# Moving the lookup picks of an attention-and-FFN layer between periods, and a reordered prologue

## The chip, the cores and the metric

One core of one Trainium2 chip runs the whole layer in one launch. The metric is the device time of that core in microseconds; three runs of the kernel before have a median of 978.82 us (975.13 to 981.93). The core has a tensor engine (PE), a vector engine (DVE), a scalar engine (ACT), a general engine (POOL) and a queue engine that only issues transfers (SP); ACT and POOL can issue transfers too.

## What is computed

A pre-norm transformer layer on x of 4 batches x 1024 rows x 256 columns in float32. First attention with 16 heads of 16 columns, with RMS-normalised queries and keys and a causal softmax; then a gated FFN of 688 inner columns whose three weight matrices are given as integer indices into a table of 16 numbers.

```python
x = x + _L0_attn_ref(_layernorm(x, axis=-1), w_qkv, b_qkv, q_ln_w, k_ln_w, w_out, b_out)
x = x + _L0_ffn_ref(_layernorm(x, axis=-1), lut, gate_idx, up_idx, down_idx)

def _ghost_linear(x, idx, lut):
    w = lut[idx]
    return jnp.einsum('bsh,oh->bso', x, w)
```

## The kernel before, in words

The program is written out by hand, one instruction stream per engine, with semaphores between them. It has a prologue, four attention bodies (one per batch), and then the FFN over 512-row chunks.

**Prologue.** x of batch 0 and the projection weights are loaded, x is normalised (statistics on DVE, inverse roots on POOL, the result `xn` on DVE), PE transposes and projects it to queries, keys and values, and the queries and keys go through DRAM into the stacked tiles `qs` and `ks`. The rows of `ks` that carry a constant are written by a memset on POOL; `steps_made` tells SP that it is done. The bias row is cut into three bfloat16 parts on DVE (`bias_cut`); SP waits for that before it issues the three bias rows, `w_out` and the table `lut`. DVE's product of the two norm weights (`lnw`, line 903) waits for three constants: the two norm weights and `lut`. The integer indices of the FFN weights (tile `wlook`, read as integers) are asked for on ACT's queue at the very start, cast and transposed into `idxT` after the projections.

**Attention bodies.** A body works through 4 groups of heads, each with 20 units (a block of 256 queries against a block of 128 keys; 80 units in all). Two units make a period, so a body has 40 periods. In each period PE computes the scores of units ahead, ACT takes their exponentials (line 725), and PE multiplies them with the values (line 1327). Beside that, PE computes the plain scores of later groups once more into three PSUM banks (`fill`, line 1164) and DVE takes row maxima from those banks (lines 864 and 868); PE may write a bank again only when DVE has read it. Further jobs are placed in fixed periods by `place_jobs`: normalising (`X`), projecting (`QK`, `R`, `T`) the rows of the next batch stand in periods 4 to 22, one row tile every two periods from `FIRST_X` = 4 on; `C`, `OT`, `OP` finish heads and rows, and `N` hands the maxima of the next group over in periods 7, 17, 27 and 37. The first three bodies have a next batch (`nxt`), the last has none.

**The lookup.** The weights of the FFN are looked up during the first three bodies. One step is a pick on DVE (line 1046: `picked` = `lut[j]` where `idxT` equals j, for 484 columns) and an add on POOL (line 589: `wlook` += `picked`). There are 16 table entries x 3 column chunks = 48 steps a body, handed out to the periods by `lut_steps(p)`. `picked` has two buffers, so a pick waits for the add of the pick before last (`picked_free`). On DVE the picks stand last in a period, behind the maxima, jobs and the normalisation of the next row tile; on POOL the adds stand behind the root of the same period. ACT waits for the last add (`lut_done`) before it starts the last body.

Of the kernel before, what the change touches and what calls it, by code (L numbers as in the profile page):

```python
# [1 line left out]

# [3 lines left out]
F32 = mybir.dt.float32  # L6
# [11 lines left out]
LEAST = -3.0e38  # L18
LIFT = 256.0
STEP = 4096.0  # L20


class Tally:
# [22 lines left out]
def layer_kernel(nc, x, w_qkv, b_qkv, q_ln_w, k_ln_w, w_out, b_out, lut, gate_idx, up_idx, down_idx, out):  # L46
# [6 lines left out]
    RT = S // P  # L53
# [79 lines left out]
    NPER = NU // 2  # L133
# [14 lines left out]
    FIRST_X = 4  # L148
# [2 lines left out]

    def lut_steps(p):

        return 2 if p % NPER in (3, NPER - 2) else 1

    assert sum(lut_steps(p) for p in range(NP)) == NLUT * LUTB


# [59 lines left out]
    with ExitStack() as ctx:  # L218
        def sb(name, shape, dt=F32):
            return ctx.enter_context(nc.sbuf_tensor(name, shape, dt))  # L220

        def sem(name):
            return ctx.enter_context(nc.semaphore(name))
# [18 lines left out]
        xin = sb("xin", [P, RT, D])  # L242
# [34 lines left out]
        with ExitStack() as attention:  # L277
            def sba(name, shape, dt=F32):
                return attention.enter_context(nc.sbuf_tensor(name, shape, dt))
# [8 lines left out]
            ks_all = sba("ks", [P, NG, HP, S], F16)  # L288
# [30 lines left out]
                return k, RING[k]  # L319


        bias_in, consts_in, x_in = sem("bias_in"), sem("consts_in"), sem("x_in")
        weights_in, wout_in = sem("weights_in"), sem("wout_in")
        w_hi, w_cut = sem("w_hi"), sem("w_cut")
# [12 lines left out]
        p1_ready, steps_made, scale_ready = sem("p1_ready"), sem("steps_made"), sem("scale_ready")  # L337
# [24 lines left out]
        x_rows = x.rearrange("b (t p) d -> b p t d", p=P)  # L362
# [40 lines left out]
        @block.sync  # L403
        def _(sp):
            n = Tally(sp)
            sp.dma_start(xin[:, :, :], x_rows[0]).then_inc(x_in, 16)
            sp.dma_start(bias_row[:, 0:3 * D], b_qkv.partition_broadcast(3)).then_inc(bias_in, 16)
            sp.dma_start(bias_row[:, 3 * D:], b_out.partition_broadcast(3)).then_inc(bias_in, 16)
            sp.dma_start(w_stage, w_qkv.rearrange("(k p) n -> p k n", p=P)).then_inc(weights_in, 16)
# [118 lines left out]
        def _(pool):  # L528
# [19 lines left out]
            def roots_of_rows(m):  # L548

                pool.wait_ge(var_ready, n(var_ready))  # L550
                nc.gpsimd.tensor_tensor(rstd[:, 0:m], var[:, 0:m], minus_half[:, 0:m], ALU.pow).then_inc(rstd_ready, 1)  # L551
# [10 lines left out]
            nc.gpsimd.memset(vaug[:, :, :, :].rearrange("p t h c -> p (t h c)"), 0.0).then_inc(pool_self, 1)  # L562
            pool.wait_ge(pool_self, n(pool_self))
            nc.gpsimd.memset(vaug[:, :, :, HD:HD + 1], 1.0).then_inc(vaug_made, 1)
            roots_of_rows(RT)
            nc.gpsimd.memset(ks_all[:, :, :, :].rearrange("p g h s -> p (g h s)"), STEP).then_inc(steps_made, 1)
            for kind, t in STEPS:
                if kind == "QK":
                    roots_of_qk(t)
# [36 lines left out]
        def _(act):  # L606
# [31 lines left out]


            full = (OC - 1) * P  # L640
            for i, src in enumerate((gate_idx, up_idx)):
                act.dma_start(idx_gu[:, i, 0:OC - 1, :], src[0:full, :].rearrange("(c p) d -> p c d", p=P)).then_inc(idx_in, 16)
                act.dma_start(idx_gu[0:LAST, i, OC - 1, :], src[full:, :]).then_inc(idx_in, 16)
# [22 lines left out]
            for seq, (parts0, rows, to, _) in enumerate(IDX_BANKS):  # L666
                act.wait_ge(idx_bank, seq + 1)
                for p0 in parts0:
                    for c0, at, cols in to:
                        last = nc.scalar.copy(idxT[p0:p0 + rows, c0:c0 + cols],  # L670
                                              PROLOGUE[seq % 4].bitcast(BF16)[p0:p0 + rows, at:at + cols])
                last.then_inc(idx_bank_free, 1)
# [93 lines left out]
        def _(dve):  # L766
            n = Tally(dve)

            def own():

                nc.vector.engine_nop().then_inc(dve_self, 1)
                dve.wait_ge(dve_self, n(dve_self))
# [27 lines left out]
            def rows_var(m):  # L800

                own()
                for t in range(m):
                    nc.vector.bn_aggr(mv[:, t, :], stats[:, t, :])
                own()
                nc.vector.tensor_scalar(var[:, 0:m], mv[:, 0:m, 1], 1e-5, None, ALU.add).then_inc(var_ready, 1)  # L806
# [2 lines left out]

                return nc.vector.tensor_scalar(to, row, mv[:, t, 0:1], rstd[:, t:t + 1], ALU.subtract, ALU.mult)  # L810

            def batch_stats(i):

                if i == 0:
                    dve.wait_ge(x_in, n(x_in, 16))
                for t in (2 * i, 2 * i + 1):
                    nc.vector.bn_stats(stats[:, t, :], xin[:, t, :])
                if i == RT // 2 - 1:
                    rows_var(RT)
# [51 lines left out]
            def cut_maxima():  # L871
# [3 lines left out]
                own()  # L875
                nc.vector.tensor_scalar(mcut[:, 0, :], mrow[:, :], -1.0 / STEP, None, ALU.mult)
                own()
                nc.vector.scalar_tensor_tensor(out=mcut[:, 1, :], in0=mrow[:, :], scalar=-1.0 / STEP, in1=mcut[:, 0, :],
                                               op0=ALU.mult, op1=ALU.subtract).then_inc(mcut_ready, 1)
# [7 lines left out]

            dve.sem_inc(xn_free, 2)
            for i in range(RT // 2):
                batch_stats(i)  # L890
            dve.wait_ge(bias_in, 16 * 2)
            nc.vector.tensor_copy(bias_cut[:, 0, :], bias_row[:, :])
            own()
# [535 lines left out]
```

## Time and profile before

| What | Value |
|---|---|
| median of three runs | 978.82 us |
| profiled execution | 981.04 us, of which the span of the trace is 979.2 us |
| busy share of the span | PE 79%, DVE 76%, ACT 50%, POOL 25% |
| chain that ended last, by engine | DVE 43%, PE 41%, ACT 7%, POOL 0% |
| mean granted TensorE clock | 0.933 of full speed |

The span is counted from the first to the last instruction; the execution's own time is 1.84 us more. The prologue ends near 100 us, the three bodies with a next batch run to about 282, 452 and 636 us, the last one to about 760 us, and the FFN fills the rest. A busy share over the whole span mixes these; which engine sets the time is read from one stretch at a time.

### The profile page before, as it was taken

How to read it: one execution, taken by the hardware profiler on the slowest of the kernel's cores; microseconds unless marked ns; L12 is line 12 of the kernel's file. 1: busy time of each engine (PE TensorE's matmuls, PEld its weight loads, DVE VectorE, ACT ScalarE, POOL GpSimd, SP SyncE). 2: the span in 40 equal slices, each digit the busy share in tenths (PEclk: the TensorE clock that was granted, in tenths of full speed). 3: DMA queues.
4: the chain of work that ended last, by engine and by line, in shares of the span. 5: the costliest groups of instructions: out<-in, count | busy, mean ns of one | idle time of the engine just before them, and what ended most of it. 6: DMA issues, size and time to landing. Idle time of an engine off the chain costs nothing.

```text
span 979.2 us, 20068 instructions
## 1 busy us (share of the span) xinstructions
PE 775.6 (79%) x7366; PEld 484.8 (50%) x7366; DVE 740.4 (76%) x2227; ACT 485.7 (50%) x750; POOL 242.3 (25%) x237
## 2 busy tenths in 40 slices
PE   0734678787887878785888877798779899999998
PEld 0520444343454434343444434454335687888887
DVE  8528787889978788994888799768883466667675
ACT  1450366666655666663575666467788112121111
POOL 6220043435424433542343434300000000000000
PEclk9965599999999999998898999989999799999999
DMA  5032200002230000324001012230001011111100
GB/s 184 22 102 60 77 2 24 22 23 89 75 110 12 23 23 29 90 69 111 12 2 44 24 55 82 70 79 2 2 14 46 31 45 43 43 43 43 42 25 21
DMA packets 52999, 46.89 MB, mean 48 GB/s; under 512 B 7494, under 2 KB 46249, under 8 KB 52908
## 3 DMA queue, kind: packets, MB, share of 16 engines
q1 hardware_dynamic: 51196, 43.57, 14.8%
q10 hardware_dynamic: 1712, 2.11, 0.6%
q8 instruction: 57, 0.93, 0.4%
q14 instruction: 34, 0.28, 0.1%
HBM read 28.61 MB, written 16.78 MB: 46 GB/s over the span
## 4 chain that ended last, share of the span: by engine, by line
DVE 43%; PE 41%; ACT 7%; issue 5%; PEld 1%; POOL 0%; ACTq 0%; DVEq 0%; DMA 0%; PEldq 0%; SPq 0%; POOLq 0%
DVE maxj L864 14%; PE sc L1375 10%; DVE mfull L868 10%; PE ov L1327 6%; PE mx L1164 4%; DVE picked L1046 4%; PE sc L1191 3%; PE mx L1393 3%; ACT probs L725 3%; PE ms L1139 2%; DVE parts L849 2%; PE mx L1139 2%; PE ms L1164 2%; DVE xnT L1079 1%; PE sc L1186 1%
## 5 line engine op out<-in xcount | busy, mean ns | idle before, releaser
L725 ACT ACTIVATE probs<-sc,escale 128x1024 f32<-128x1024 f32 x320 | 321.9, 1032 | 122.7 <-PE sc L1191 113.0
L589 POOL TENSOR_TENSOR wlook<-wlook,picked 128x484 f32 (+1 forms) x144 | 177.3, 1237 | 296.9 <-DVE picked L1046 296.5
L864 DVE CUSTOM_DVE_ANT_0 maxj<-mx,causal 128x128 bf16<-128x128 f32 (+3 forms) x344 | 152.7, 484 | 18.1 <-PE mx L1164 9.9
L1327 PE MATMUL ov<-probs,vaug 128*32 128x256 f32 (+1 forms) x2560 | 165.7, 378 | 0.0
L1164 PE MATMUL mx<-ks,qs 48*128 48x512 f16 (+3 forms) x518 | 120.1, 351 | 49.9 <-DVE mdiag L864 23.6
L868 DVE TENSOR_REDUCE mfull<-mx 128x1 f32<-128x512 f32 x174 | 115.2, 684 | 32.6 <-PE mx L1164 20.4
L1191 PE MATMUL sc<-qs,ks 50*128 50x256 f16 (+1 forms) x1280 | 121.9, 269 | 18.5 <-issue 9.9
L1327 PEld LDWEIGHTS ov<-probs,vaug 128*32 128x32 f32 x2560 | 68.7, 112 | 69.9 <-issue 40.6
L1164 PE MATMUL ms<-ks,qs 48*128 48x512 f16 (+3 forms) x250 | 78.3, 355 | 25.8 <-DVE mdiag L864 10.3
L864 DVE CUSTOM_DVE_ANT_0 maxj<-ms,causal 128x384 bf16<-128x384 f32 (+3 forms) x168 | 77.5, 489 | 25.2 <-PE mx L1164 20.8
L551 POOL TENSOR_TENSOR rstd<-var,minus_half 128x4 f32<-128x4 f32 (+1 forms) x12 | 16.4, 1370 | 319.0 <-DVE var L806 319.0
L751 ACT ACTIVATE probs<-sc 128x512 f32<-128x512 f32 x40 | 23.9, 598 | 124.4 <-PE sc L1375 124.4
L1191 PEld LDWEIGHTS sc<-qs,ks 50*128 50x128 f16 x1280 | 50.0, 96 | 69.1 <-issue 41.8
L868 DVE TENSOR_REDUCE mfull<-ms 128x1 f32<-128x512 f32 x82 | 56.0, 684 | 25.1 <-PE mx L1164 24.4
L1164 PEld LDWEIGHTS mx<-ks,qs 48*128 48x128 f16 x518 | 38.0, 98 | 74.4 <-issue 37.1
L1375 PE MATMUL sc<-xTh,whi 128*128 128x512 f32 x176 | 70.1, 398 | 5.8 <-issue 2.5
L1375 PE MATMUL sc<-xTh,wlo 128*128 128x512 f32 x176 | 69.5, 395 | 0.0
L1375 PE MATMUL sc<-xTl,whi 128*128 128x512 f32 x176 | 69.5, 395 | 0.0
L1046 DVE TENSOR_SCALAR picked<-idxT,lut_sb 128x484 f32 (+1 forms) x144 | 65.0, 465 | 0.0
L1079 DVE TENSOR_TENSOR xnT<-probs,sc 128x512 f32<-128x512 f32 (+1 forms) x48 | 33.0, 688 | 42.0 <-ACT probs L751 41.6
L1393 PE MATMUL mx<-whi,hhi 128*128 128x256 f32 x192 | 55.9, 295 | 2.6 <-DVE hhi L1083 2.2
L1393 PE MATMUL mx<-wlo,hhi 128*128 128x256 f32 x192 | 53.1, 282 | 0.0
(208 smaller groups left out, 1440.6 us busy)
## 6 DMA issues: line engine op xcount, KB each, us to landing
parts_scratch<-parts SPq DMA_DIRECT2D x16, 512.0 KB, 3.2
qs<-parts_scratch SPq DMA_DIRECT2D x96, 64.0 KB, 2.3
ks<-parts_scratch SPq DMA_DIRECT2D x96, 64.0 KB, 2.3
xin<-in_L_attn_x_dram SPq DMA_DIRECT2D x4, 1024.0 KB, 7.2
xres<-in_L_attn_x_dram SPq DMA_DIRECT2D x32, 128.0 KB, 2.2
x_scratch<-x2t SPq DMA_DIRECT2D x32, 128.0 KB, 1.7
xin<-x_scratch SPq DMA_DIRECT2D x8, 512.0 KB, 3.9
out_dram<-x2t SPq DMA_DIRECT2D x32, 128.0 KB, 1.7
```

The source lines that it names most:

```text
L589: nc.gpsimd.tensor_tensor(w, w, picked[:, step % 2, 0:LW], ALU.add).then_inc(picked_free, 1)
L725: nc.scalar.activation(probs[:, u % NPROBS, :, 0:w], sc[:, u % 2, :, 0:w], ACT.Exp, scale=escale[:, 0:1]).then_inc(exp_done, 1)
L864: last = nc.vector.tensor_tensor_reduce(out=maxj[:, k, col:col + w], in0=src, in1=causal[:, BANK - w:], scale=1.0, scalar=LEAST, op0=ALU.a ...
L868: last = nc.vector.reduce_max(mfull[:, at], src, AX_X)
L1046: nc.vector.tensor_scalar(picked[:, step % 2, 0:LW], idxT[:, bass.ds((b * LUTB + i) * LW, LW)], float(j), lut_sb[:, j:j + 1], ALU.is_equal ...
L1079: nc.vector.tensor_tensor(hf[rows, oc % 2, :], silu[rows, oc % 2, :], up[rows, :], ALU.mult)
L1139: last = nc.tensor.matmul(m[:, 0:w], (xTh if xh else xTl)[:, t // TC, k, t % TC * P:(t % TC + 1) * P], (wqh if wh else wql)[:, k, c0:c0 + ...
L1164: last = nc.tensor.matmul(ms[par][:, col:col + w], qs[g][rows, hh, qt * P:(qt + 1) * P], ks[g][rows, hh, k0:k0 + w], start=True, stop=True)
L1191: last = nc.tensor.matmul(sc[:, u % 2, par * HP + hh, 0:w], ks[g][rows, hh, kt * P:(kt + 1) * P], qs[g][rows, hh, q0:q0 + w], start=not is ...
L1327: last = nc.tensor.matmul(ov[32 * h:32 * (h + 1), QC - w:QC], vaug[:, kt, g * GH + h, :], probs[:, u % NPROBS, h % 2 * HP + h // 2, 0:w], ...
L1375: last = nc.tensor.matmul(dst, weight(at(k, oc), P, wh), (xTh if xh else xTl)[:, c, k, :], start=i == 0, stop=i == len(terms) - 1)
L1393: last = nc.tensor.matmul(YB[i][:, 0:D], (hhi if hh else hlo)[:, oc, t * P:(t + 1) * P], weight(DOWN0 + oc * D, D, wh), start=oc == 0 and ...
```

## The change

The change does four things. `lut_steps` hands out the 48 steps of a body in another way: none in periods 5 to 18, one in periods 1, 2, 4 and 19, two in periods 0 and 3 and in each period from 20 on. Per body, periods 5 to 18 lose 17 steps, period 0 gains one, and periods 20 to 39 gain 16 (all but 23, 28, 33 and 38, which had two). In the prologue, x comes in four transfers of two row tiles each with a semaphore of its own; ACT's five index loads wait for the last of these and for the projection weights; and the memset of `ks` is written as 4-byte elements and stands ahead of the roots on POOL.

```diff
+STEP_PAIR = struct.unpack("<f", struct.pack("<ee", STEP, STEP))[0]
     def lut_steps(p):
-        return 2 if p % NPER in (3, NPER - 2) else 1
+        if p >= FIRST_X + 2 * RT:
+            return 2
+        return {0: 2, 1: 1, 2: 1, 3: 2, FIRST_X: 1, FIRST_X + 2 * RT - 1: 1}.get(p, 0)
...
+        x_first = [sem(f"x_first{i}") for i in range(RT // 2)]
...
-            sp.dma_start(xin[:, :, :], x_rows[0]).then_inc(x_in, 16)
+            for i in range(RT // 2):
+                sp.dma_start(xin[:, 2 * i:2 * i + 2, :], x_rows[0][:, 2 * i:2 * i + 2, :]).then_inc(x_first[i], 16)
...
+            nc.gpsimd.memset(ks_all[:, :, :, :].rearrange("p g h s -> p (g h s)").bitcast(F32), STEP_PAIR).then_inc(steps_made, 1)
             roots_of_rows(RT)
-            nc.gpsimd.memset(ks_all[:, :, :, :].rearrange("p g h s -> p (g h s)"), STEP).then_inc(steps_made, 1)
...
+            act.wait_ge(x_first[RT // 2 - 1], 16)
+            act.wait_ge(weights_in, 16)
...
-            def batch_stats(i):
+            def batch_stats(i, first=False):
-                if i == 0:
+                if first:
+                    dve.wait_ge(x_first[i], 16)
+                elif i == 0:
                     dve.wait_ge(x_in, n(x_in, 16))
...
-                batch_stats(i)
+                batch_stats(i, True)
```

DVE in body 0, from the normalisation of the last row tile to the end of period 18 (`mfull` are row maxima, `parts`, `xTl` and `qkn` belong to the projection of the next batch). Before:

```order
L1046 TENSOR_SCALAR picked<-idxT,lut_sb 128x484
L868 TENSOR_REDUCE mfull<-mx 128x1
L868 TENSOR_REDUCE mfull<-ms 128x1
L849 TENSOR_TENSOR parts<-mx,parts 128x4x128
L776 ISA
L842 TENSOR_TENSOR xTl<-mx,xTh 128x2x128
L868 TENSOR_REDUCE mfull<-ms 128x1
L868 TENSOR_REDUCE mfull<-mx 128x1
L832 TENSOR_SCALAR qkn<-qkraw,rs 128x256
L834 SCALAR_TENSOR_TENSOR qkn<-qkraw,rs,lnw 128x256
L1046 TENSOR_SCALAR picked<-idxT,lut_sb 128x484 x2
```

The same place after the change (line numbers have moved by up to ten):

```order
L818 TENSOR_SCALAR xn<-xin,mv,rstd 128x256
L784 ISA
L878 TENSOR_REDUCE mfull<-mx 128x1
L878 TENSOR_REDUCE mfull<-ms 128x1
L859 TENSOR_TENSOR parts<-mx,parts 128x4x128
L784 ISA
L852 TENSOR_TENSOR xTl<-mx,xTh 128x2x128
L878 TENSOR_REDUCE mfull<-ms 128x1
L878 TENSOR_REDUCE mfull<-mx 128x1
L842 TENSOR_SCALAR qkn<-qkraw,rs 128x256
L844 SCALAR_TENSOR_TENSOR qkn<-qkraw,rs,lnw 128x256
L874 ISA maxj,mdiag<-mx,causal 128x128
```

The picks of periods 17 and 18 are gone, and the maxima follow the normalisations directly.

DVE in body 0, periods 21 and 22 (`rden` and `attn` finish a block of heads). Before:

```order
L1005 RECIPROCAL rden<-mx 128x8
L771 ISA
L1007 TENSOR_TENSOR attn<-mx,rden 128x2x64
L1046 TENSOR_SCALAR picked<-idxT,lut_sb 128x484
L868 TENSOR_REDUCE mfull<-ms 128x1
L868 TENSOR_REDUCE mfull<-mx 128x1
```

After the change:

```order
L1015 RECIPROCAL rden<-mx 128x8
L779 ISA
L1017 TENSOR_TENSOR attn<-mx,rden 128x2x64
L1056 TENSOR_SCALAR picked<-idxT,lut_sb 128x484 x2
L878 TENSOR_REDUCE mfull<-ms 128x1
L878 TENSOR_REDUCE mfull<-mx 128x1
```

One more pick stands between the jobs of period 21 and the first maxima of period 22.

POOL in the prologue, from the last constant to the first root of the queries and keys. Before:

```order
L545 MEMSET minus_half 128x8
L562 MEMSET vaug 128x4096
L564 MEMSET vaug 128x128
L551 TENSOR_TENSOR rstd<-var,minus_half 128x8
L566 MEMSET ks 128x8192
L556 TENSOR_SCALAR sse<-ss 128x2
```

After the change:

```order
L551 MEMSET minus_half 128x8
L568 MEMSET vaug 128x4096
L570 MEMSET vaug 128x128
L571 MEMSET ks 128x4096
L557 TENSOR_TENSOR rstd<-var,minus_half 128x8
L562 TENSOR_SCALAR sse<-ss 128x2
```

The memset of `ks` has moved ahead of the roots of the rows and has half as many elements.

## Rows read from the trace of the kernel before

**Rows 1.** Windows: stretch, us, busy PE, PEld, DVE, ACT, POOL, clock, DMA share, GB/s.
```profile
140.00:207.00 67.00, 55.64 (x534) 29.24 (x531) 53.58 (x168) 43.20 (x78) 25.71 (x30) 0.92 0.08 25
310.00:378.00 68.00, 55.85 (x555) 29.57 (x553) 54.96 (x172) 44.22 (x83) 26.28 (x30) 0.95 0.08 25
491.00:559.00 68.00, 56.85 (x549) 29.97 (x545) 54.82 (x176) 43.47 (x81) 26.62 (x30) 0.92 0.08 25
214.00:282.00 68.00, 53.97 (x688) 28.97 (x688) 63.14 (x208) 41.08 (x50) 28.32 (x23) 1.00 0.23 69
384.00:452.00 68.00, 54.42 (x698) 29.18 (x692) 63.50 (x210) 41.25 (x50) 28.32 (x23) 1.00 0.23 69
565.00:634.00 69.00, 55.44 (x692) 29.31 (x688) 63.26 (x208) 41.03 (x49) 28.31 (x23) 0.98 0.23 68
```

**Rows 2.** Chain that ended last, shares by line: 310 to 378, then 384 to 452.
```profile
by line: DVE maxj L864 18.4%; DVE mfull L868 13.8%; PE ms L1139 7.6%; DVE picked L1046 7.3%; DVE parts L849 5.9%; ACT probs L725 5.7%; PE mx L1164 4.7%; PE ov L1327 4.2%; DVE qkn L834 3.5%; issue 3.4%; ACT parts L634 3.3%; DVE qkn L832 2.3%
...
by line: DVE maxj L864 27.6%; DVE mfull L868 21.8%; DVE picked L1046 11.3%; PE ov L1327 5.6%; PE mx L1164 3.6%; PE mx L1299 3.1%; DVE attnTl L983 3.0%; issue 2.8%; PE sc L1191 2.4%; ACT probs L725 1.6%; PE sc L1186 1.6%; ACT attnTh L716 1.6
```

**Rows 3.** Timeline, DVE's picks; columns: start, length (us), instruction, count.
```profile
384.89 0.47 DVE L1046 TENSOR_SCALAR picked<-idxT,lut_sb 128x484 f32 x1
387.10 0.46 DVE L1046 TENSOR_SCALAR picked<-idxT,lut_sb 128x484 f32 x1
...
403.61 0.47 DVE L1046 TENSOR_SCALAR picked<-idxT,lut_sb 128x484 f32 x1
...
410.13 0.84 DVE L1046 TENSOR_SCALAR picked<-idxT,lut_sb 128x484 f32 x2
...
584.27 0.47 DVE L1046 TENSOR_SCALAR picked<-idxT,lut_sb 128x484 f32 x1
...
592.11 0.84 DVE L1046 TENSOR_SCALAR picked<-idxT,lut_sb 128x484 f32 x2
...
633.58 0.47 DVE L1046 TENSOR_SCALAR picked<-idxT,lut_sb 128x484 f32 x1
```

**Rows 4.** Timeline, PE in body 1; in brackets idle time before, and its releaser.
```profile
328.81 0.39 PE L1164 MATMUL mx<-ks,qs 48*128 48x512 f16 x2 [0.45 <-DVE mdiag L864]
...
336.96 0.38 PE L1136 MATMUL ms<-bias,ones 128*128 128x512 bf16 x1 [1.34 <-DVE mdiag L864]
```

**Rows 5.** Timeline, POOL and ACT at the start of the last body.
```profile
629.60 2.55 POOL L589 TENSOR_TENSOR wlook<-wlook,picked 128x484 f32 x2 [3.21 <-DVE picked L1046]
634.12 1.20 POOL L589 TENSOR_TENSOR wlook<-wlook,picked 128x484 f32 x1 [1.97 <-DVE picked L1046]
...
635.90 2.94 ACT L725 ACTIVATE probs<-sc,escale 128x1024 f32<-128x1024 f32 x3 [2.36 <-POOLq L596]
```

**Rows 6.** Timeline of the prologue; last line: DMA issues, KB and us to landing.
```profile
3.84 3.62 DVE L790 COPY later_b<-later 64x128 bf16<-64x128 bf16 x1
3.90 3.51 POOL L562 MEMSET vaug<- 128x4096 f32 x1 [0.23 <-issue]
...
7.87 0.19 DVE L792 COPY key_rows<-identb 64x128 bf16<-64x128 bf16 x1
...
15.13 7.37 POOL L566 MEMSET ks<- 128x8192 f16 x1
...
16.80 6.16 DVE L810 TENSOR_SCALAR xn<-xin,mv,rstd 128x256 f32<-128x256 f32 x2
...
19.46 0.47 SPq L417 DMA_DIRECT2D lut_sb<-in_L_ffn_lut_dram  x1
...
22.89 0.41 DVE L903 TENSOR_TENSOR lnw<-lnw 128x256 f32<-128x256 f32 x1
...
lut_sb<-in_L_ffn_lut_dram SPq DMA_DIRECT2D x1, 8.0 KB, 2.6
```

**Rows 7.** Windows of two stretches of body 1; columns as in rows 1.
```profile
349.90:353.30 3.40, 1.71 (x16) 0.89 (x14) 3.13 (x14) 2.31 (x4) 2.53 (x2) 1.00 0.00 0
353.30:356.70 3.40, 3.37 (x26) 1.16 (x26) 2.59 (x8) 0.44 (x2) 0.31 (x1) 0.50 0.48 154
```

More of the change, by code:

```diff
@@ L1 @@
+import struct
 from contextlib import ExitStack
```

## The prediction

> **What bounds the kernel now.** The page has PE busy 79% and VectorE (DVE) 76% of the span, so neither bounds it as a whole. I read the windows first, and cut each of the three batch bodies with a next batch into two stretches, by the picks on DVE: from the pick of period 5 to those of period 18, where the change takes 17 picks away, and from period 20 to 39, where it adds 16. In the first three lines of [rows 1] DVE is busy 53.6 to 55.0 of 67 or 68 us and PE about 56; neither is full, so the time goes into a chain that hops between them. In the last three DVE is busy 63.1 to 63.5 of 68 or 69: there it is the bound, and 4.5 to 5.7 us a body are left idle. The chain that ended last, summed by line over the two stretches of body 1 [rows 2], has the picks at 7.3% and 11.3%.
>
> **A pick's price.** One pick shows 0.46 us, a pair 0.84 us [rows 3]: 0.84 - 0.46 = 0.38 us of DVE each, the rest being overlap with the next instruction. That is the unit below.
>
> **Picks removed, periods 5 to 18.** 17 x 0.38 = 6.5 us of DVE a body, of which 7.3% x 68 = 5.0 us stand on the chain (13 picks); the other four lie in waits for PE and are worth nothing. A pick on the chain is worth its full price only where the engine that takes over had been waiting for at least as long. In [rows 4] PE waits 0.45 us for DVE after the pair of period 8, which is 0.76 us, and 1.34 us after the picks of periods 9 and 10: 0.45 + 0.38 + 0.38 = 1.21 of 1.52 us, so 80%. Gain: 80% of 5.0 = 4.0 a body, **-12.0 us** in all. Bounds: 0, if PE's own order decides at every hop, and -15.0. The adds on POOL that go with these picks leave the same periods; I give that nothing, since no line of [rows 2] stands on POOL.
>
> **Picks added, periods 20 to 39.** 16 x 0.38 = 6.1 us a body. Of the 24 picks there now (9.1 us), 11.3% x 68 = 7.7 us stand on the chain, 84%. The same share of the new ones: 5.1 us a body, **+15.3 us**. Bounds: 6.1 a body if none hides (+18.3); 6.1 - 4.5 = 1.6 if every idle microsecond of DVE takes one (+4.8). Behind each pick on DVE stand the next period's maxima over the PSUM banks, and PE waits for those banks; so I stay close to the upper end.
>
> **Picks that meet adds.** POOL needs 2.55 us for a pair of adds [rows 5]. The picks of periods 20 and 21 start 387.10 - 384.89 = 2.21 us apart [rows 3], 2.59 with one pick more, and the adds of a pair begin about 0.54 us after it (633.58 to 634.12 at the last pick [rows 3, 5]), so they end 3.09 us after its start. The second pick of the next pair, at 2.59 + 0.38 = 2.97, waits some 0.1 us for its buffer. Only such short periods show it. I take 0.3 us a body, **+0.9 us**; bounds 0 and 3.6 (1.2 a body, if the first pick of a pair too had to stand behind the running add, 3.09 - 2.59 = 0.5 us, in the two or three shortest periods). On the first pick the rows are silent. The Trainium skill (SBUF — State Buffer, "Who interferes with whom") says that VectorE in a two-port mode and GpSimd take a shared port pair as an exclusive lock for a whole instruction, and that the later one blocks; by it the upper bound would hold. The prologue here shows such blocking (next part), but no pick in this trace starts inside an add.
>
> **Ends of bodies.** ACT starts the last body when POOL's last add is done: the add at 634.12 takes 1.20 us, and ACT's first exponential comes at 635.90 after a wait on POOL's queue [rows 5]. Period 39 now has two picks, so two adds, 2.55 - 1.20 = **+1.3 us**, once. One pick more in period 0 costs 0.38 in body 0 at most and lies in the restart of the others: **+0.4 us**, bounds 0 and 1.1.
>
> **Prologue.** The memset of ks goes from 8192 two-byte to 4096 four-byte elements, as long as that of vaug: 3.51 instead of 7.37 us [rows 6]. Today it runs beside the row normalisation, and the first of two xn instructions ends only when it ends (6.16 us for both). Moved up, it follows the vaug memset (3.90 + 3.51) and the short one for the ones column, at about 7.8 us. There DVE has its table copies: the copy at 3.84 was held for 3.62 us by the vaug memset [rows 6], so I expect the copy at 7.87 to be held until 11.4. Everything on DVE behind it, through the bias cut, comes 3.5 us later (16.8 becomes 20.3), and the xn pair then runs free and ends at 21.1 instead of 22.96. But SP issues the bias rows, w_out and lut only after the bias cut: lut's issue at 19.46 becomes 23.0, and it lands 2.6 us later, 25.6. DVE's next instruction, the lnw product now at 22.89, waits for lut (its wait counts three constants). So the gain turns into 25.6 - 22.9 = **+2.6 us**, all of it passed on to the first projection. Bounds: if DVE's copies win the port, bias cut and lut stay where they are, and the product starts when lut lands at 22.06 instead of 22.89: -0.8. x in four pieces buys nothing: DVE's statistics of x start today straight behind its own memsets and copies, not behind the transfer, and the held copies make them later still. The index loads, now behind x and w_qkv, are needed only after 60 us; three more issues on SP put w_qkv some 1.4 us back, and it is used at 25 us.
>
> **The clock.** TensorE's granted clock has a mean of 0.92 to 0.95 in the removing stretches [rows 1], so 2 x (0.08 x 67 + 0.05 x 68 + 0.08 x 68) = 28 us at the lower level (1.2 GHz instead of 2.4), and almost none in the adding ones except in body 2 (0.98). In [rows 7] it fell when PE had been waiting on and off for DVE and ACT (busy 1.71 of 3.40 us), and the second line is one stay at the lower level; 28 us make about eight like it. One stay costs about 1.3 us: periods 26 to 28 take 592.11 - 584.27 = 7.84 us in body 2, which has one, and 410.13 - 403.61 = 6.52 in body 1 [rows 3]. Taking picks out shortens PE's waits and should remove some of the eight; adding picks lengthens them where the clock is now full. I take two stays fewer, **-2.5 us**; bounds -10.4 (all eight) and +8 (six new ones). The Trainium skill's rule (TensorE: Matmul & The Clock Gate, on the gate) that idling brings the throttle back agrees with [rows 7].
>
> **Sum.** -12.0 + 15.3 + 0.9 + 1.3 + 0.4 + 2.6 - 2.5 = +6.0 us. The profiled run took 981.04 us, 2.2 above the median of 978.82; so 987.0 on its scale and **985 us** on that of the median: half a per cent slower, within the 1% that a measurement of this kernel can tell from no change. This case's own range is 978 to 992.
>
> **Rivals.**
> The second picks hide. DVE's 4.5 idle us a body in periods 20 to 39 [rows 1] take them in, and the addition costs 1.6 instead of 5.1 a body: 985 - 10.5 = 974.5 us, not slower. For it: the idle time is there. Against: 84% of the present picks stand on the chain, although each could have hidden in the same waits. It decides above about 2.0 us hidden per body.
> The clock recovers altogether in periods 5 to 18: all eight stays go, 985 - 7.9 = 977 us. For it: the stays follow PE's waits, which the picks lengthen. Against: most of those waits come from other hops.
> The clock falls in periods 20 to 39 instead. Two more picks in a short period put PE below what it does now, and it pays at half speed on a chain with DVE: with two to three new stays in each body and none saved, 985 + 2.5 + 7 x 1.3 = 997 us, slower. For it: body 2 shows one such stay there already [rows 3]. Against: DVE, not PE, bounds these periods. It decides from about four new stays.
> The prologue's copies win the port: 985 - 3.4 = 981.5 us. The copy at 3.84 lost against a memset that started later, at 3.90, which speaks against it.
>
> **Chances.** The forecast with the prologue either way 0.52, second picks hidden 0.14, clock recovered 0.13, clock fallen 0.21. Faster by over 1% (below 969) needs two of the favourable ones together: 0.07. Slower by over 1% (above 988.6): the fallen clock and the upper part of the forecast's range, 0.33. Within: 0.60. The range 973 to 997 leaves out the tails of these.
>
> **What would show it.** Removed: body 1's periods 5 to 18 about 4 us shorter, with DVE busy 6.5 us less. Added: periods 20 to 39 about 5 us longer, DVE idle under 5 us. Ends: POOL's pair of adds ahead of ACT's first exponential of the last body. Prologue: a table copy of some 3.5 us on DVE, lut issued near 23 us, the lnw product near 25.6. Clock: the mean of the same stretches, above 0.95 in the first and not under 0.95 in the second. The forecast is wrong if the second stretch grows by under 3 us a body, or if the clock moves by more than the two stays.

## The result, and the profile after

The changed kernel takes 1007.9 us (median of four runs, 1006.25 to 1010.61), the kernel before 978.23 in the same comparison: a ratio of 1.0304 (95% interval 1.0262 to 1.0347), 3% slower. The forecast was 985 us with a range of 973 to 997. The profiled run took 1008.09 us, 27.1 us more in its span than before.

Page of the changed kernel: span, busy tenths of DVE and granted clock in 40 slices, shares of the chain that ended last, and two groups (busy us, mean ns of one | idle before).

```profile
span 1006.3 us, 20071 instructions
...
DVE  7528686898978878987577789868985376767775
...
PEclk9965588997988999879789988989999999999999
...
PE 45%; DVE 35%; ACT 10%; issue 6%; PEld 1%; ACTq 1%; SPq 0%; DMA 0%; POOL 0%; DVEq 0%; PEldq 0%; POOLq 0%
...
L595 POOL TENSOR_TENSOR wlook<-wlook,picked 128x484 f32 (+1 forms) x144 | 182.2, 1283 | 191.1 <-DVE picked L1056 191.1
...
L1056 DVE TENSOR_SCALAR picked<-idxT,lut_sb 128x484 f32 (+1 forms) x144 | 63.4, 479 | 0.0
```

The mean granted clock of TensorE fell from 0.933 to 0.910. As the clock has two levels, one half of the other, the time at the lower one is 2 x 0.067 x 979.2 = 131 us before and 2 x 0.090 x 1006.3 = 181 us now: 50 us more.

Windows of the changed kernel between the same points of the program as in [rows 1], with the same columns (the clock is the third number from the end): periods 5 to 18 of bodies 0, 1, 2, then periods 20 to 39.

```profile
146.00:209.00 63.00, 53.63 (x531) 29.30 (x529) 48.29 (x157) 42.30 (x78) 6.25 (x13) 0.95 0.09 27
325.00:390.00 65.00, 55.64 (x559) 30.02 (x554) 49.85 (x160) 43.87 (x83) 6.54 (x14) 0.95 0.09 26
516.00:579.00 63.00, 53.34 (x545) 29.12 (x539) 48.74 (x158) 42.85 (x79) 6.47 (x14) 0.97 0.09 27
215.00:295.00 80.00, 61.66 (x692) 32.13 (x688) 71.14 (x225) 41.39 (x49) 48.27 (x38) 0.89 0.19 57
396.00:476.00 80.00, 62.65 (x688) 32.62 (x688) 70.88 (x223) 41.30 (x49) 48.33 (x38) 0.87 0.19 57
585.00:665.00 80.00, 60.90 (x687) 31.68 (x686) 71.17 (x223) 40.63 (x49) 49.17 (x39) 0.89 0.20 59
```

Against [rows 1] the first three are 4, 3 and 5 us shorter, -12 us, as forecast. The other three are 12, 12 and 11 us longer, +35 us where +15 were forecast. And they are not longer because DVE is full: its idle time in them rose from 4.9, 4.5 and 5.7 us to 8.9, 9.1 and 8.8. What fell is the clock, from 1.00, 1.00 and 0.98 to 0.89, 0.87 and 0.89. The other 4 us: the first body starts 3.3 us later, the opening periods of the three bodies take 4.9 us more, and the last body with the feed-forward part 4.2 us less.

Two new things stand in the second stretches. Here is a hand-over in body 0: `mrow` joins the maxima of a group of heads, `mcut` is made from it, TensorE transposes it, and the next group's scores wait for the transfer that follows. First DVE, then POOL (start us, us).

```profile
237.09 0.85 DVE L884 TENSOR_TENSOR mrow<-mdiag,mfull 128x32 f32<-128x32 f32 x1
237.98 0.18 DVE L886 TENSOR_SCALAR mcut<-mrow 128x32 f16<-128x32 f32 x1
```

```profile
235.35 2.54 POOL L595 TENSOR_TENSOR wlook<-wlook,picked 128x484 f32<-128x484 f32 x2 [0.82 <-DVE picked L1056]
```

The same place in the kernel before:

```profile
232.50 0.19 DVE L874 TENSOR_TENSOR mrow<-mdiag,mfull 128x32 f32<-128x32 f32 x1
```

```profile
231.15 1.22 POOL L589 TENSOR_TENSOR wlook<-wlook,picked 128x484 f32<-128x484 f32 x1 [1.78 <-DVE picked L1046]
```

Before, the only add ends at 231.15 + 1.22 = 232.37, 0.13 us ahead of mrow. With a second pick a second add runs until 235.35 + 2.54 = 237.89, mrow starts inside it and ends only when it ends: 0.85 us instead of 0.19. This happens at six hand-overs (program periods 26 and 36 of three bodies). Six picks are held in the same way. First DVE, with a pair of picks (otherwise 0.85 us), then POOL.

```profile
218.45 1.14 DVE L1056 TENSOR_SCALAR picked<-idxT,lut_sb 128x484 f32<-128x484 bf16 x2
219.52 0.68 DVE L878 TENSOR_REDUCE mfull<-ms 128x1 f32<-128x512 f32 x1
```

```profile
216.41 2.54 POOL L595 TENSOR_TENSOR wlook<-wlook,picked 128x484 f32<-128x484 f32 x2 [3.39 <-DVE picked L1056]
219.29 2.53 POOL L595 TENSOR_TENSOR wlook<-wlook,picked 128x484 f32<-128x484 f32 x2 [0.35 <-DVE picked L1056]
```

The maximum at 219.52 reads PSUM, starts inside an add too, and keeps its 0.68 us. So 6 x 0.66 + 6 x 0.29 = 5.7 us are time in which a running add of POOL holds DVE. The Trainium skill (SBUF — State Buffer, "Who interferes with whom") says that a DVE instruction with two SBUF inputs contends with a GpSimd instruction that reads SBUF, and that tensor_reduce never does on trn2; mrow, with both inputs in SBUF (0.85 us instead of 0.19), and mfull (0.68 us either way) agree.

The late hand-over shows on TensorE. Waits of TensorE in periods 20 to 39 of body 0 (waiting instruction, cause, us, times, longest): after, then before.

```profile
PE mx L1182 <- DVE mcut L888: 1.7, 1, 1.7
```

```profile
PE mx L1172 <- DVE mcut L878: 0.9, 1, 0.9
```

### The profile page after: what moved, and what is told of

Same layout as the page of the kernel before. It is cut to its first block, busy times and chain, and to the rows that moved or that the text cites. A ratio compares the mean times of both kernels' runs of the same rounds, so it can differ in the third digit from the quotient of the medians.

```text
span 1006.3 us, 20071 instructions
## 1 busy us (share of the span) xinstructions
PE 793.9 (79%) x7366; PEld 494.0 (49%) x7366; DVE 746.9 (74%) x2227; ACT 485.4 (48%) x750; POOL 242.1 (24%) x237
## 4 chain that ended last, share of the span: by engine, by line
PE 45%; DVE 35%; ACT 10%; issue 6%; PEld 1%; ACTq 1%; SPq 0%; DMA 0%; POOL 0%; DVEq 0%; PEldq 0%; POOLq 0%
DVE maxj L874 10%; PE sc L1385 9%; PE ov L1337 8%; DVE mfull L878 7%; PE mx L1174 4%; DVE picked L1056 4%; PE sc L1201 4%; ACT probs L733 3%; PE mx L1149 3%; PE mx L1403 3%; PE ms L1149 3%; PE ms L1174 2%; DVE parts L859 2%; PE sc L1196 2%; ACT parts L640 2%
## 5 line engine op out<-in xcount | busy, mean ns | idle before, releaser
L595 POOL TENSOR_TENSOR wlook<-wlook,picked 128x484 f32 (+1 forms) x144 | 182.2, 1283 | 191.1 <-DVE picked L1056 191.1
L1337 PE MATMUL ov<-probs,vaug 128*32 128x256 f32 (+1 forms) x2560 | 170.2, 386 | 0.0
L874 DVE CUSTOM_DVE_ANT_0 maxj<-mx,causal 128x128 bf16<-128x128 f32 (+3 forms) x344 | 152.8, 485 | 23.0 <-PE mx L1174 12.3
L1174 PE MATMUL mx<-ks,qs 48*128 48x512 f16 (+3 forms) x518 | 123.0, 360 | 52.2 <-DVE mdiag L874 22.7
L1201 PE MATMUL sc<-qs,ks 50*128 50x256 f16 (+1 forms) x1280 | 125.9, 277 | 19.0 <-ACT probs L733 9.0
L1201 PEld LDWEIGHTS sc<-qs,ks 50*128 50x128 f16 x1280 | 52.2, 99 | 69.8 <-issue 40.9
L562 POOL TENSOR_SCALAR sse<-ss 128x2 f32<-128x2 f32 x32 | 7.0, 219 | 208.8 <-ACT sqj L633 208.8
```

What stands on the lines that cost most here:

```text
L595: nc.gpsimd.tensor_tensor(w, w, picked[:, step % 2, 0:LW], ALU.add).then_inc(picked_free, 1)
L874: last = nc.vector.tensor_tensor_reduce(out=maxj[:, k, col:col + w], in0=src, in1=causal[:, BANK - w:], scale=1.0, scalar=LEAST, op0=ALU.a ...
L1174: last = nc.tensor.matmul(ms[par][:, col:col + w], qs[g][rows, hh, qt * P:(qt + 1) * P], ks[g][rows, hh, k0:k0 + w], start=True, stop=True)
L1201: last = nc.tensor.matmul(sc[:, u % 2, par * HP + hh, 0:w], ks[g][rows, hh, kt * P:(kt + 1) * P], qs[g][rows, hh, q0:q0 + w], start=not is ...
L1337: last = nc.tensor.matmul(ov[32 * h:32 * (h + 1), QC - w:QC], vaug[:, kt, g * GH + h, :], probs[:, u % NPROBS, h % 2 * HP + h // 2, 0:w], ...
```

## The experiments

Periods are cut here at ACT's exponentials, two a period; DVE comes to the picks of a program period when ACT is one or two periods further. A "stay" is time without a break at the lower clock. The time of before, measured beside each kernel, is 978.7 to 979.7 us.

**The prologue alone.** Only the picks go back:

```diff
-        if p >= FIRST_X + 2 * RT:
-            return 2
-        return {0: 2, 1: 1, 2: 1, 3: 2, FIRST_X: 1, FIRST_X + 2 * RT - 1: 1}.get(p, 0)
+        return 2 if p % NPER in (3, NPER - 2) else 1
```

> The new prologue with the picks where they were before. In the trace of the changed kernel the first body starts 3.3 us later than in the one before, and nothing of the prologue's work reaches into the bodies. Theory (the parts add up): the time of before plus about 3 us, 981 to 982 us. Rival (the later start shifts where TensorE's clock falls, or x in four transfers is paid again in the bodies): 985 us or more. Rival (the prologue's 3.3 us is made good by the first body): 978 us.

980.93 us, ratio 1.002 (0.9993 to 1.0047). The prologue brings no more than a few microseconds of loss, and none that this can tell from nothing.

**The picks alone.** The same two lines the other way round, in the kernel before.

> The new places of the picks with the old prologue. Theory (the parts add up): the changed kernel's time less the 3.3 us by which its first body starts later, 1003 to 1005 us, with periods 20 to 39 about 11 to 12 us longer in each body than before and periods 5 to 19 about 4 us shorter. Rival (both parts together make the loss): under 1000 us.

1002.65 us, 1.0241 (1.0174 to 1.0309): 24 of the 30 us of loss. With the 2 us of the prologue alone 4 remain, which the width of the intervals leaves open. Periods 20 to 39 grew by 10.0, 10.2 and 11.9 us.

**The removal alone.** Periods 20 to 39 with as many picks as before; 16 of 48 picks and adds of a body are not made.

```diff
         if p >= FIRST_X + 2 * RT:
-            return 2
+            return 2 if p % NPER in (3, NPER - 2) else 1
```

> The changed kernel with periods 20 to 39 given back the number of picks that they had before (24 a body, not 40), so 16 of 48 picks and adds of a body are not made and the look-up table is left incomplete. This is the removal in periods 5 to 18 and the prologue without the addition. Theory (removal is worth 4 us a body as forecast, and the loss lies in the addition alone): 978.2 + 3.3 - 12.2 = 969 to 970 us, with periods 20 to 39 as long as before. Rival (the removal itself changes the pace or the clock of what follows): periods 20 to 39 longer than before by over 2 us a body, 976 us or more.

972.31 us, 0.9939 (0.9906 to 0.9972), 2 us above the expectation. Periods 20 to 39 are 2.4 and 1.4 us longer than before and 1.4 us shorter in the three bodies, so nearly all of their growth comes with the added picks. The 16 picks a body cost 1007.9 - 972.3 = 35.6 us, 0.74 us each, with 0.38 us of DVE behind each. The run also prices the clock. Its bodies 0 and 1 do the same work in periods 23 and 24:

```profile
216.40:226.40 10.00, 8.57 (x70) 3.58 (x70) 8.16 (x19) 5.22 (x7) 3.57 (x4) 0.66 0.29 85
384.90:392.90 8.00, 5.93 (x70) 2.78 (x70) 7.60 (x19) 5.24 (x7) 2.48 (x3) 1.00 0.26 72
```

In body 0, 2 x 0.34 x 10.0 = 6.8 us are at the lower clock and the two periods take 2.0 us more: 0.3 us for each microsecond. The kernel before shows the same rate with no edit at all. Its 72 runs beside these kernels reach from 971.1 us at a mean clock of 0.951 (95 us at the lower level) to 986.7 us at 0.923 (152 us), and a straight line through all of them rises by 0.28 us for each microsecond.

**Short adds.** The order and the waits of all engines stay; POOL's adds shrink, and the table is incomplete.

```diff
-                        nc.gpsimd.tensor_tensor(w, w, picked[:, step % 2, 0:LW], ALU.add).then_inc(picked_free, 1)
+                        nc.gpsimd.tensor_tensor(w[:, 0:32], w[:, 0:32], picked[:, step % 2, 0:32], ALU.add).then_inc(picked_free, 1)
```

> The changed kernel with every POOL add cut to 32 of its 484 columns, so the look-up table is left incomplete; DVE's picks keep their number, order and waits, and no DVE instruction should start inside an add any more. Theory (the lost time in periods 20 to 39 is partly DVE instructions held by a running add, 1.9 us a body in the trace, and the late hand-over of the maxima brings TensorE's clock down): mrow back at 0.19 us from 0.86, no pick over 0.47 us, fewer stays at the lower clock in periods 23 to 39, 1007.9 - 6 - about 6 of clock = 994 to 998 us. Rival 1 (the picks' own DVE time and their place ahead of the maxima is all of it): 1007 us, less 1.3 for the shorter last adds, so 1005 to 1008. Rival 2 (the adds cause all that the forecast missed, about 20 us): 986 to 989 us.

994.0 us, 1.0155 (1.0079 to 1.0232). No mrow and no pick is held any more. The hand-over of body 0, DVE, then POOL:

```profile
236.59 0.19 DVE L884 TENSOR_TENSOR mrow<-mdiag,mfull 128x32 f32<-128x32 f32 x1
```

```profile
234.86 0.63 POOL L595 TENSOR_TENSOR wlook<-wlook,picked 128x32 f32<-128x32 f32 x2 [2.73 <-DVE picked L1056]
```

14 us are gone (the four runs spread over 8.6), with DVE doing as many picks in the same order. That is more than the 5.7 us of holding and the 1.3 of the last add; periods 20 to 39 are now 9.4, 7.0 and 4.5 us longer than before, instead of 11.6, 12.3 and 11.5. The rest has the size of the clock's part: the four runs have 153 us at the lower level on average, those of the changed kernel 182, and 29 x 0.28 = 8 us. Period 38 takes 6.4 us in bodies 1 and 2, at full clock, which is the 5.6 of before and two picks; in body 0 it takes 7.9 with a stay of 3.4 us, so a stay can come there without a held mrow.

**TensorE kept busy.** Five matmuls into a bank that is overwritten next, where TensorE waits for mcut:

```diff
             def transpose_maxima(group, fillers=0):
                 m = take("N", group)
+                for _ in range(fillers):
+                    nc.tensor.matmul(m[:, :], identb[:, :], causal[:, :], start=True, stop=True)
...
-                        transpose_maxima(job[1])
+                        transpose_maxima(job[1], 5 if nxt and job[1] in (0, 3) else 0)
```

> The changed kernel with five extra matmuls (128x512, bf16, 0.2 us each) on TensorE ahead of the transpose of the maxima in periods 27 and 37 of the first three bodies, where TensorE waits 1.66 and 0.92 us for DVE's mcut; they write the bank that this transpose then overwrites, so the result stays the same. DVE, POOL and the picks are untouched. Theory (TensorE's clock falls behind these waits, and the stays at the lower clock at periods 28 and 38 cost 1.3 us each 3.4 us): the stays at period 28 (10.2, 3.4 and 6.8 us in the three bodies) and 38 (3.4 each) go, and with them about 11 us: 996 to 999 us. Rival (the clock is a bystander; DVE's picks set the pace): periods 28 and 38 keep their length, 1007 to 1010 us. Rival (the extra matmuls delay the hand-over): 1010 us or more.

998.29 us, 1.0186 (1.0149 to 1.0224): more work, and 9.6 us less. Period 38 of body 0, in the changed kernel, with the extra matmuls, and before (columns as above):

```profile
278.00:286.20 8.20, 6.14 (x51) 4.09 (x49) 5.46 (x15) 2.60 (x3) 2.70 (x3) 0.79 0.21 65
```

```profile
275.90:282.90 7.00, 5.59 (x55) 3.30 (x54) 5.36 (x15) 2.59 (x3) 2.67 (x3) 1.00 0.25 75
```

```profile
267.30:272.90 5.60, 4.66 (x51) 2.89 (x49) 4.03 (x10) 2.59 (x3) 1.20 (x1) 1.00 0.30 94
```

With DVE and POOL as they were, the clock stays at full speed and the period is 1.2 us shorter (1.1 to 1.2 in all three bodies). What remains above the kernel before, 1.4 us, is the second picks of program periods 35 and 36 and one held mrow: 2 x 0.38 + 0.66 = 1.42. At period 28 the fillers only moved the stays (shorter in body 0, longer in body 1, gone in body 2). Elsewhere stays came and went where nothing was changed: the opening periods of bodies 1 and 2 got 2.5 and 3.7 us shorter, periods 5 to 19 1.4 to 2.1 longer. So the 9.6 us are not all the fillers' own, though in sum they match the clock: 148 us at the lower level on average instead of 182, and 34 x 0.28 = 9.5 us.

The Trainium skill (TensorE: Matmul & The Clock Gate, on the HAM clock gate) says that the throttled state is the default and activity releases it; period 38 at 0.79 and 1.00 agrees.

**No picks around the hand-over.**

```diff
-            return 2
-        return {0: 2, 1: 1, 2: 1, 3: 2, FIRST_X: 1, FIRST_X + 2 * RT - 1: 1}.get(p, 0)
+            return 0 if p % NPER in (6, 7) else 2
+        return {0: 2, 1: 1, 2: 1, 3: 2, 4: 1, 6: 2, 7: 2, 8: 2, 9: 2, 19: 1}.get(p, 0)
```

> The changed kernel without picks in periods 26, 27, 36 and 37, ahead of the hand-over of the maxima; these eight picks a body stand in periods 6 to 9, two each, instead. Theory (the loss is gathered at the hand-over: two pairs of picks in front of it, mrow held 0.66 us by a running add, and the clock after it): mrow back at 0.19 us, periods 28 and 38 near the 4.5 and 5.6 us that they had before, no stay at the lower clock there in most bodies; 4 (mrow) + 9 (picks) + 6 to 11 (clock) less about 3 for the picks in periods 6 to 9 gives 984 to 992 us. Rival (every pick costs its 0.38 us wherever it stands in periods 20 to 39, and the same in periods 6 to 9): 1005 to 1008 us.

996.08 us, 1.0151 (1.0115 to 1.0188), short of the expectation, and mrow stood at 0.86 us in all six places. I had taken away the wrong picks: those of program period 26 stand behind mrow on DVE. The adds that hold it belong to the pair of period 25. Yet 12 us are gone, and the time at the lower level is down to 132 us on average from 182. Period 38 of body 0:

```profile
273.30:279.60 6.30, 4.75 (x51) 2.89 (x49) 4.39 (x12) 2.60 (x3) 0.17 (x1) 1.00 0.27 84
```

It runs at full clock in all three bodies although mrow is held. Against before that is 0.66 for mrow, 0.38 for the second pick of period 35 and -0.38 for the missing one of period 36: 5.6 + 0.66 = 6.3 us. So the hold alone does not bring the stay; the picks of periods 36 and 37, which stand behind mrow, seem to have a part in it.

**mrow cleared.** One pick less in program periods 25 and 35, two more in period 11:

```diff
-            return 2
-        return {0: 2, 1: 1, 2: 1, 3: 2, FIRST_X: 1, FIRST_X + 2 * RT - 1: 1}.get(p, 0)
+            return 1 if p % NPER == 5 else 2
+        return {0: 2, 1: 1, 2: 1, 3: 2, FIRST_X: 1, 11: 2, FIRST_X + 2 * RT - 1: 1}.get(p, 0)
```

> The changed kernel with one pick instead of two in periods 25 and 35, the pairs whose second add is still running when mrow starts; the two picks a body stand in period 11, ahead of 2.0 us in which DVE waits for TensorE. The run without picks in periods 26, 27, 36 and 37 left mrow at 0.86 us in all six places, so these were not the adds that hold it. Theory (mrow is held by the add of the pick two program steps earlier): mrow at 0.19 us in all twelve, periods 28 and 38 shorter by 0.66 + 0.38 us where the clock stays full, 6.3 us in all for three bodies, and some of the stays behind the hand-over gone: 996 to 1001 us. Rival (mrow waits for something else, as an earlier DVE instruction): mrow stays at 0.86 us, 1005 to 1007 us. Rival (picks in period 11 cost what they save): 1007 us or more.

988.01 us, 1.0094 (1.006 to 1.0128): six picks of 144 moved, and 20 of 30 us are back. DVE and POOL at the hand-over of body 0, and period 38:

```profile
236.12 0.19 DVE L884 TENSOR_TENSOR mrow<-mdiag,mfull 128x32 f32<-128x32 f32 x1
```

```profile
234.77 1.22 POOL L595 TENSOR_TENSOR wlook<-wlook,picked 128x484 f32<-128x484 f32 x1 [0.82 <-DVE picked L1056]
```

```profile
274.50:280.50 6.00, 4.67 (x51) 2.89 (x49) 4.44 (x11) 2.60 (x3) 2.56 (x2) 1.00 0.27 88
```

The add ends 0.13 us ahead of mrow, as before. Directly the move is worth 6 x (0.66 + 0.38) = 6.2 us; the rest fits the clock. The profiled run has a mean clock of 0.932 over 987.3 us, 134 us at the lower level instead of 181, and 47 x 0.3 = 14 us. My expectation had counted only some of the stays.

**Before, with picks moved among periods 5 to 19.**

```diff
+        if 5 <= p < 20:
+            return 0 if p in (10, 11, 14, 15, 17, 18) else 2
         return 2 if p % NPER in (3, NPER - 2) else 1
```

> The kernel before with the picks of periods 5 to 19 moved among themselves: none in periods 10, 11, 14, 15, 17 and 18, two in each of the other nine; the same 18 in all, the rest and the prologue as before. In the trace of the changed kernel the removal shortened periods 11, 15 and 18, by 1.2 to 2.2 us each, which are those with a stay at the lower clock, and changed periods 5 to 10, 13, 14 and 16 by under 0.3. Theory (what the removal gained in periods 5 to 18 is mostly the clock behind three spots, not the picks' own time): periods 5 to 19 become 3 to 4 us shorter a body with as many picks, 966 to 970 us. Rival (a pick costs the same wherever it stands in these periods): 977 to 980 us. Rival (two picks in one period cost more than two in two): 981 us or more.

986.75 us, 1.0061 (1.0037 to 1.0085): my theory fell, the last rival held. Two picks in period 5 brought an add over the mrow of period 6 in each body (three at 0.86 us), period 8 grew by 1.05 us in body 0, which is the hold and one pick (0.66 + 0.38), and by 2.2 in the others, where stays of 3.4 us appeared. Periods 11 and 15 did get shorter in some bodies, but a gap in one place is paid for by a pair in another.

**The prologue mended.** Two lines in the kernel before:

```diff
-            nc.gpsimd.memset(ks_all[:, :, :, :].rearrange("p g h s -> p (g h s)"), STEP).then_inc(steps_made, 1)
+            nc.gpsimd.memset(ks_all[:, :, :, :].rearrange("p g h s -> p (g h s)").bitcast(F32), STEP_PAIR).then_inc(steps_made, 1)
...
             sp.dma_start(lnw[:, D:], k_ln_w.partition_broadcast(P)).then_inc(consts_in, 16)
+            sp.dma_start(lut_sb[:, :], lut.partition_broadcast(P)).then_inc(consts_in, 16)
...
-            sp.dma_start(lut_sb[:, :], lut.partition_broadcast(P)).then_inc(consts_in, 16)
```

> The kernel before with only two lines of the prologue changed: the ks memset as 4096 four-byte elements in its old place behind the row statistics, and lut asked for with the norm weights, ahead of the bias rows. Theory (the changed prologue loses its gain through the held table copies and the late issue of lut): the memset runs from 15.1 to 18.7 us, the two xn instructions end near 19.5 instead of 22.96, the lnw product starts near 19.5 instead of 22.9, and the first projection comes 3 to 3.5 us earlier; 975 to 976 us. Rival (lut's landing or the weight cut on ACT holds the chain anyway): 978 to 979 us.

975.67 us, 0.9948 (0.9918 to 0.9978), as expected. DVE:

```profile
16.76 2.75 DVE L812 TENSOR_SCALAR xn<-xin,mv,rstd 128x256 f32<-128x256 f32 x2
19.43 0.41 DVE L905 TENSOR_TENSOR lnw<-lnw 128x256 f32<-128x256 f32 x1
```

The two xn instructions take 2.75 us instead of the 6.16 of [rows 6], and the lnw product comes 3.5 us earlier than in [rows 6].

**Looking for a faster kernel.** The mended prologue, with picks moved to where DVE's next instruction waits anyway:

```diff
+        if p in (16, 26, 36):
+            return 0
+        return {0: 2, 11: 3, 13: 1, 14: 2}.get(p, 2 if p % NPER in (3, NPER - 2) else 1)
-        return 2 if p % NPER in (3, NPER - 2) else 1
```

> A try at a kernel faster than both: the kernel before with the mended prologue, and five picks a body moved to where DVE waits behind them in its trace: none in periods 16, 26 and 36, where the pick stands ahead of the last maxima of the hand-over, one instead of two in period 13; period 11 has three, and 0 and 14 have two. Theory (a pick costs nothing ahead of an idle stretch of DVE and 0.38 us ahead of the maxima): 975.7 less 3 x 1.2 to 1.5 us for the moved picks, less some stays of the clock at periods 15 and 18: 964 to 972 us. Rival (moved picks cost as much where they go): 974 to 977 us. Rival (the three picks of period 11 make DVE wait for POOL): 978 us or more.

982.77 us, 1.0045 (1.002 to 1.0069): the third pick of period 11 spoils it. DVE and POOL in body 1:

```profile
346.15 1.40 DVE L1050 TENSOR_SCALAR picked<-idxT,lut_sb 128x484 f32 x1 [4.74 <-POOL wlook L593]
```

```profile
344.22 0.72 POOL L562 TENSOR_TENSOR rs<-sse,minus_half 128x2 f32<-128x2 f32 x1
344.91 2.37 POOL L593 TENSOR_TENSOR wlook<-wlook,picked 128x484 f32 x2
```

There are two buffers for picks, so the third waits for an add, and POOL's adds of this period stand behind the roots `rs` of a query tile: 4.74 us of waiting, which the kernel before has nowhere, and then a hold inside the second add.

With five extra matmuls ahead of the transpose in period 17 as well:

> The same with five extra matmuls (128x512, bf16) on TensorE ahead of the transpose of the maxima in period 17 of the first three bodies, in a bank that the transpose then overwrites; behind it TensorE waits 1.3 us for DVE in the kernel before, and a stay of 3.4 us at the lower clock follows in period 18 of every body. Theory (the stay follows that wait): no stay at period 18, 1.2 us a body less than the same without the extra matmuls, 961 to 969 us. Rival (the clock there does not depend on this wait): the same time within 1 us. Rival (the extra matmuls delay the hand-over): longer by 2 us or more.

982.66 us, 1.0039 (1.002 to 1.0057), the same. As neither kernel has a stay in period 18, this tells nothing of the cause there.

Last, two picks in period 11, and the pick of period 36 back:

```diff
-        if p in (16, 26, 36):
+        if p in (16, 26):
             return 0
-        return {0: 2, 11: 3, 13: 1, 14: 2}.get(p, 2 if p % NPER in (3, NPER - 2) else 1)
+        return {0: 2, 11: 2, 13: 1, 14: 2}.get(p, 2 if p % NPER in (3, NPER - 2) else 1)
```

> The kernel with the mended prologue and moved picks, with two picks instead of three in period 11 and the one of period 36 put back. In the run with three, DVE waited 4.74 us for POOL at the third, since POOL's adds of period 11 stand behind its roots of a query tile; periods 12 to 14 grew by 5.8 to 6.9 us a body, while the stays at the lower clock in periods 15 and 18 were gone and periods 20 to 39 were 0.4 to 1.7 us shorter. Theory (only the third pick spoils it): no wait of DVE for POOL, periods 5 to 19 about 2 us a body shorter than with the mended prologue alone, 965 to 971 us, faster than the kernel before by about 1%. Rival (the other moved picks cost in periods 13 and 17 what they save): 974 to 977 us. Rival (the clock falls in other periods instead): 977 us or more.

971.06 us, 0.9919 (0.989 to 0.9947), the fastest here and 3.7% under the changed kernel. Periods 5 to 19 are 1.7 to 1.9 us shorter in each body than with the mended prologue alone. Whether the moved picks add to that prologue is not settled: the intervals of the two kernels overlap, and they did not run side by side.

## Why the prediction was wrong

**Picks removed: right in size.** -12 us forecast, -4, -3 and -5 measured. Part of it is the clock, which I had put in a term of its own: 2 x (0.05 x 63 + 0.05 x 65 + 0.03 x 63) = 17 us at the lower level instead of 28, some 3 to 4 us. So the picks themselves are worth 8 to 9, and it is in part luck that -12 came out.

**Picks added: about right, for the picks themselves.** I forecast +15.3 us. Of the 35 measured, 5.7 are held instructions, 1.3 the last add, and the clock is 2 x (0.11 + 0.13 + 0.11) x 80 = 56 us at the lower level where [rows 1] give 3: 53 x 0.3 = 16 us. By this reckoning 12 are left for 48 picks. Period 38 at full clock shows a pick on the chain at its whole 0.38 us.

**Picks that meet adds: the first step that failed.** I put +0.9 us on it, with an upper bound of 3.6, and looked only at picks that meet adds. It measured 5.7, of which 4.0 fall on an instruction that I had not listed: mrow, 0.13 us behind an add in the kernel before. The prediction named the shared port, but weighed it for the picks alone; the trace of before had that margin, and I did not go through DVE's other instructions that read SBUF twice.

**The clock: the step that failed most.** I took two stays fewer, -2.5 us, with bounds of -10.4 and +8. Measured are 50 us more at the lower level over the whole run, 50 x 0.3 = 15 us, beyond the upper bound: a miss of 17.5 of the 23 us between forecast and result. By the means of all runs (182 us at the lower level, 123 before) it is 60 x 0.28 = 17 us. The rival of the falling clock had the mechanism. It was too cheap, with 7 stays in periods 20 to 39 where 53 us make about 15 of 3.4 us, since it asked only whether a pick more lengthens TensorE's waits and not what a late hand-over does to them. That the clock is a cause and no bystander is shown for period 38, where extra matmuls alone give 1.1 to 1.2 us back in each body; for the other stays it is inferred from their price, which the runs of the unchanged kernel confirm. What starts a stay is open: period 38 had none with mrow held (no picks around the hand-over) and one without (short adds, body 0).

**Ends of bodies: right for the last.** Period 39 of body 2 grew by 1.3 us, the pair of adds at its end (POOL, then ACT's first exponentials of the last body):

```profile
664.11 2.52 POOL L595 TENSOR_TENSOR wlook<-wlook,picked 128x484 f32 x2 [1.94 <-DVE picked L1056]
```

```profile
667.21 2.94 ACT L733 ACTIVATE probs<-sc,escale 128x1024 f32<-128x1024 f32 x3 [3.69 <-POOLq L602]
```

The openings were priced at 0.4 us and grew by 4.9, with more stays in periods 1 and 4. The added pick is not what lengthened them: body 0's opening grew by 2.2 us in the run with the prologue alone, which has no added pick, and with the added pick those of bodies 1 and 2 were 0.1 and 3.5 us shorter than before in the run with the extra matmuls. The time at the lower clock in the three openings rose from 29 to 44 us, 15 x 0.3 = 4.5 us, and in the last body with the feed-forward part, where the picks play no part, it fell from 20 to 7 us, 4 of the 4.2 us gained there. Both belong to the clock's term.

**Prologue: right, as described.** The table copy behind the held one is now held for 3.8 us as well, the transfer of lut is issued at 22.86 us, and the lnw product starts at 25.59, 2.7 us later than in [rows 6]; +2.6 was forecast. In all seven kernels with this prologue it starts 2.6 to 2.8 us later. Not all of that reaches the bodies each time: the first exponential comes 1.1 to 3.3 us later. DVE, then SP's queue:

```profile
7.45 3.81 DVE L799 COPY later_b<-later 64x256 bf16<-64x256 bf16 x1
25.59 0.43 DVE L913 TENSOR_TENSOR lnw<-lnw 128x256 f32<-128x256 f32 x1 [4.67 <-DMA lut_sb<-in_L_ffn_lut_dram]
```

```profile
22.86 0.46 SPq L423 DMA_DIRECT2D lut_sb<-in_L_ffn_lut_dram  x1
```

**The other rivals.** The second picks did not hide. DVE has the idle time, and more of it than before, but not where the picks stand. The clock did not recover altogether in periods 5 to 18: 17 of 28 us at the lower level are left. The prologue's copies did not win against the memset, as the copy of 3.81 us shows.

## What to carry to other kernels

When work is moved to an idle engine such as POOL, go through the busy engine's short instructions that read SBUF twice, and measure how far each now starts behind the other's; a margin of 0.13 us is none. A stall of under a microsecond in front of a hand-over costs more than its length if TensorE then waits and comes back at half clock, so price the clock by the waits that the change lengthens, at a rate read from two equal stretches with and without a stay, or from many runs of one kernel. A second piece of small work in the same place can cost more than the first, here 0.74 us where DVE is busy for 0.38: look up what the other engine is doing when it comes.

## What was not expected of the hardware

Five extra matmuls of 0.2 us in each of six places came with 9.6 us less time, not all of it their own doing. Stays at the lower clock moved between runs of equal work: in one run periods 23 and 24 took 10.0 us in body 0 and 8.0 in body 1. And one unchanged kernel varied by 15.6 us from run to run, almost in step with its time at the lower clock.
